# Last attention layer: the score product of a head as a 64-row tile of TensorE

**Profiler page.** One profiled execution on the slowest core, in us unless ns is written; L12 is line 12 of the kernel. 1 busy time (PEld: TensorE's weight loads), 2 busy tenths in 40 slices (PEclk: granted clock), 3 DMA queues, 4 the chain that ended last, 5 costly groups with the idle time before them and its releaser, 6 DMA issues.

```text
span 502.0 us, 10710 instructions
## 1 busy us (share of the span) xinstructions
PE 458.2 (91%) x3650; PEld 313.4 (62%) x3650; DVE 347.1 (69%) x966; ACT 314.0 (63%) x839; POOL 103.1 (21%) x114
## 2 busy tenths in 40 slices
PE   1869899989998998898988989998999999999995
PEld 0446566755765766675766756575666666666663
DVE  0276786869888967687666998888666577466671
ACT  1224777768877777787777776855566445466661
POOL 0105500005400631107211063207201045000000
PEclk9998999999999999998999999999999999999998
DMA  8800000000000000000000000000000000000000
GB/s 276 364 0 2 2 1 2 1 2 1 3 1 1 4 0 1 2 2 1 1 1 1 2 2 1 2 0 2 2 1 1 2 1 1 1 1 2 1 12 10
DMA packets 2293, 8.98 MB, mean 18 GB/s; under 512 B 320, under 2 KB 1472, under 8 KB 1984
## 3 DMA queue, kind: packets, MB, share of 16 engines
q1 hardware_dynamic: 2240, 8.30, 4.5%
HBM read 8.04 MB, written 0.26 MB: 17 GB/s over the span
## 4 chain that ended last, share of the span: by engine, by line
PE 68%; DVE 11%; issue 9%; ACT 7%; POOL 2%; DMA 1%; SPq 0%; DVEq 0%; ACTq 0%
PE ps_s L488 20%; PE ps_t L496 14%; PE ps_o L516 12%; DVE neg_max L634 4%; PE ps_o L523 3%; ACT probs L804 2%; PE ps_g L549 2%; PE ps_p L592 2%; PE ps_p L602 2%; ACT probs_t L813 2%; PE ps_g L553 1%; PE ps_g L561 1%; PE ps_g L569 1%; PE ps_g L542 1%; DMA vals<-bv_rows 1%
## 5 line engine op out<-in xcount | busy, mean ns | idle before, releaser
L496 PEld LDWEIGHTS ps_t<-w_sb,probs 128*128 128x128 f32 x912 | 112.5, 141 | 72.9 <-issue 46.8
L496 PE MATMUL ps_t<-w_sb,probs 128*128 128x128 f32 x912 | 144.0, 275 | 5.3 <-ACT probs_t L813 2.8
L804 ACT ACTIVATE probs<-biased,neg_max 128x256 f32<-128x256 f32 (+1 forms) x128 | 78.6, 614 | 82.7 <-DVE neg_max L646 81.9
L804 ACT ACTIVATE probs<-ps_s,neg_max 128x512 f32<-128x512 f32 x132 | 91.0, 689 | 61.4 <-DVE neg_max L634 60.4
L634 DVE TENSOR_REDUCE neg_max<-ps_s 128x1 f32<-128x512 f32 x132 | 88.8, 682 | 38.9 <-PE ps_s L488 38.9
L908 POOL TENSOR_SCALAR q_split_heads<-q_all,col_sb 128x256 fp32r<-128x256 f32 x56 | 51.0, 931 | 148.0 <-DVE q_split_heads L725 148.0
L654 DVE COPY probs_t<-ps_t 128x512 f32<-128x512 f32 (+1 forms) x130 | 80.1, 616 | 0.6 <-PE ps_t L496 0.2
L646 DVE CUSTOM_DVE_ANT_0 biased<-ps_s,neg_mask 128x512 f32<-128x512 f32 x64 | 44.2, 690 | 41.6 <-PE ps_s L488 41.4
L813 ACT COPY probs_t<-ps_t 128x512 f32<-128x512 f32 (+1 forms) x130 | 67.4, 518 | 4.7 <-PE ps_t L496 4.7
L516 PE MATMUL ps_o<-probs_t,vals 128*8 128x128 f32 (+2 forms) x1312 | 67.8, 280 | 1.0 <-DVE attn_high L674 0.8
L516 PEld LDWEIGHTS ps_o<-probs_t,vals 128*8 128x8 f32 (+2 forms) x1312 | 50.1, 112 | 13.9 <-issue 12.3
(11 more groups left out here) (120 smaller groups left out, 597.4 us busy)
## 6 DMA issues: line engine op xcount, KB each, us to landing
w_sb<-rest_w SPq DMA_DIRECT2D x1, 4096.0 KB, 18.2
vals<-early_w SPq DMA_DIRECT2D x1, 1344.0 KB, 8.6
ctx_sb<-ctx_t SPq DMA_DIRECT2D x1, 512.0 KB, 4.3
bv_sb<-bv_row SPq DMA_DIRECT2D x1, 512.0 KB, 18.5
w_sb<-first_w SPq DMA_DIRECT2D x1, 384.0 KB, 3.1
x<-x_t SPq DMA_DIRECT2D x1, 256.0 KB, 3.3
vals<-dist SPq DMA_DIRECT2D x1, 256.0 KB, 9.9
attn<-mask SPq DMA_DIRECT2D x1, 256.0 KB, 10.2
```

Of the source, the lines that this page charges most:

```text
L496: mm = pe.transpose(ps_t[:, u.n % 2, c * P:(c + 1) * P], probs[:, u.n % 3, c * P:(c + 1) * P], w("ident"))
L804: act.activation(probs[:, u.n % 3, 0:s.keys], src, ACT.Exp, bias=neg_max[:, u.n % 8:u.n % 8 + 1], scale=-1.0 if s.bias else 1.0, accum_out ...
```

**Old kernel.**

- measured time, median of 3: 502.65 us
- span of the profiled execution: 502.0 us
- TensorE matmul busy: 458.2 us (91%)
- VectorE busy: 347.1 us (69%)
- ScalarE busy: 314.0 us (63%)
- GpSimd busy: 103.1 us (21%)
- head cuts of GpSimd for `q_heads`, first layer with heads and last together (L906): 28 records, 25.3 us, mean 923 ns
- score products of the last layer (L488, `keys_low` and `keys_high`): 128 records of 593 ns mean, 65.4 us
- chain that ended last, by engine: PE 68%, DVE 11%, issue 9%, ACT 7%

**Reference program.**

```python
qh = (q @ Wq + bq).reshape(B, Lq, H, D)      # H = 16, D = 64
kh = (k @ Wk + bk).reshape(B, Lk, H, D)
vh = (v @ Wv + bv).reshape(B, Lk, H, D)
attn = jnp.einsum('bqhd,bkhd->bhqk', qh, kh) / sqrt(128)
attn = softmax(where(mask, -inf, attn))
out = jnp.einsum('bhqk,bkhd->bqhd', attn, vh).reshape(B, Lq, H * D)
out = layernorm(out @ Wfc + bfc + q) * gamma + beta
```

**Modification.** In the last layer the projected queries with their bias go straight into `q_heads`, two heads in 128 partitions, with no copy and no zeros. The score product of a head takes the 64 partitions that hold it, of queries and of keys, and goes to row 0 or row 64 of the array as a 64-row tile. There is still one product per unit, and the units keep their order. The waits on cut heads become waits on the two halves of the projection (heads 0 to 7, then 8 to 15).

```diff
 def q3(r):
-    return [("PE", "q3_proj", r), ("DVE", "q3_bias", r, 0), ("DVE", "q3_bias", r, 1)] + (
-        [("DVE", "q3_heads", i) for i in range(2)] if r == 0 else [])
+    return [("PE", "q3_proj", r), ("DVE", "q3_bias", r, 0), ("DVE", "q3_bias", r, 1)]
...
+                if s.layer == "3" and u.qt == 0 and u.h == H // 2:
+                    pe.wait_ge(glue, SECOND_HEADS_READY[s.b])
...
+                if s.layer == "3":
+                    rows = slice(u.h % 2 * HW, (u.h % 2 + 1) * HW)
+                    pe.matmul(ps_s[:, u.n % 2, 0:s.keys], q_heads[rows, s.b, u.h // 2, u.qt * P:(u.qt + 1) * P],
+                              keys3(u.h // 2)[rows, s.b * s.keys:(s.b + 1) * s.keys], start=True, stop=True,
+                              tile_position=(u.h % 2 * HW, 0)).then_inc(scores_ready, 1)
+                    return
...
-                elif name == "q3_heads":
-                    n = FIRST_HEADS["3"] // 2
-                    for h in range(args[0] * n, (args[0] + 1) * n):
-                        ins = dve.tensor_scalar(q_heads[:, b, h, :], q_all[:, h // 2, :], col("hm64", h % 2), None, ALU.mult)
                 elif name == "q3_bias":
-                    heads_are_cut(dve, k)
                     for i in (2 * args[1], 2 * args[1] + 1):
-                        ins = dve.tensor_scalar(q_all[:, i, :], ps_g[:, i // 2, i % 2 * SQ:(i % 2 + 1) * SQ],
+                        ins = dve.tensor_scalar(q_heads[:, b, 4 * args[0] + i, :], ps_g[:, i // 2, i % 2 * SQ:(i % 2 + 1) * SQ],
                                                 col("bq3", 4 * args[0] + i), -float(P) ** -0.5, ALU.add, ALU.mult)
...
-                elif layer == "3":
-                    ins = pool.tensor_scalar(q_heads[:, b, h, :], q_all[:, h // 2 % 4, :], col("hm64", h % 2), None, ALU.mult)
```

More of the change, by code:

```diff
@@ L216 @@
 POOL_HEADS = {}
+SECOND_HEADS_READY = {}
 _k = 0
@@ L231 @@
         _k += 1
[L232 to L236, removed]
+        if _step[1:] == ("q3_bias", 0, 1):
+            HEADS_READY[_next, _s.b] = _k
+        if _step[1:] == ("q3_bias", 1, 1):
+            SECOND_HEADS_READY[_s.b] = _k
+        if _step[-1] == 1 and _step[1] == "q_heads":
+            HEADS_READY[_next, _s.b] = _k
+            _heads = range(FIRST_HEADS[_next], H)
             POOL_AT[_t] += [(_k, _s.b, _next, _h) for _h in _heads]
@@ L486, in scores @@
                 else:
-                    k = keys3(u.h // 2) if s.layer == "3" else keys[s.layer]
+                    k = keys[s.layer]
                 pe.matmul(ps_s[:, u.n % 2, 0:s.keys], q, k[:, s.b * s.keys:(s.b + 1) * s.keys],
```

**Estimate beforehand.** The prediction took TensorE's own stream to bound the last layer. Freed work and halved rows counted zero; 64 tile visits at 0.26 us added 16.6 us to 502.65, giving 519 us, 80% range 502 to 525.

**Effect.** Change in run time: +3.9%.

The changed kernel takes 523.19 us (median of 4 runs, 522.14 to 524.07), the kernel before 503.41 us in the same comparison (4 runs, 502.25 to 504.42): ratio 1.0394, 95% interval 1.0367 to 1.0420, so +19.8 us. The profiled execution of the kernel after took 523.27 us, with a span of 521.1 us.

The account below looks back on a forecast made before the run.

Parts of the forecast that it names:

- TensorE bounds the layer, and the freed work is worth nothing: Last layer: TensorE busy 29.94 of 30.00 us, so removing 28 GpSimd and two VectorE head cuts counts as zero.
- The count of VectorE's cuts in the prediction: Head cuts the change takes off VectorE: two, counted as zero time.
- Half the rows, the same stream: Last layer's 64 score products: each still streams 512 columns in 0.86 us, so halving contracted rows gains nothing.
- The price of a visit to the tile: Each of 64 last-layer scores pays one way in and out, 0.09 + 0.17 = 0.26 us; 16.6 us in all.
- The stop of 0.09 us: Gap read at the values product: first load at 442.60, though the four transposes should end at 442.51.
- the way in: From full-array transposes into the score's 64-row tile: estimated at 0.09 us per unit.
- the way out: From the score's tile back to full-array transposes: estimated at 0.17 us, read from idle after the values product's loads.
- The way in which it would not have been slower: Row tile loads into the spare weight buffer without emptying the array; about 502 us. Chance of within 0.5%: 0.23.

**Why the prediction was right about the direction and short on the price.**

**The main cause.** Each score product on a 64-row tile stands between products of the full array, and each change of tiling (a passage between full array, 64-row tiles and tiles 64 columns wide) holds up TensorE, which is the engine that sets the time there. For two units (a unit is one head of 128 queries) the changes rise from two to six and the time from 3.88 to 4.56 us, which is 0.17 us per added change; 32 pairs x 0.68 = 21.8 us, and the last layer grew by 21.7 us (150.8 to 172.5). With the product put back on 128 rows and every other edit kept, the kernel took 503.74 us, the time before (ratio 0.9984, interval 0.9956 to 1.0011). With the pair's products made one after the other on one tile, so that four changes were left, two units took 4.21 us and the kernel 512.44 us; that order on 128 rows left the last layer at 150.6 us. The Trainium skill, TensorEngine Tiling (Array Packing), Key Properties, says that changing the tiling mode, and not just the tile, drains the engine. These runs agree: with all products on the tile at row 0 the layer took the same 172.5 us as with row 0 and row 64 in turn.

**TensorE bounds the layer, and the freed work is worth nothing.** The prediction said that only TensorE's own stream can move the end, and that the head cuts taken off GpSimd and VectorE count as zero. Right. GpSimd lost 28 instructions and 25.2 us, VectorE four instructions, and with this relief kept and the product back on 128 rows the last layer took 150.7 us, where it had taken 150.8. The count of VectorE's cuts in the prediction was that of one batch; it is four in all, with no effect on the sum.

**Half the rows, the same stream.** The prediction said that contracting over half the rows does not shorten a product. Right. When each score product was issued twice, the second one on the same tile cost 0.86 us, the 0.86 us of a product on 128 rows.

**The price of a visit to the tile.** Here the prediction fell short. It took 0.09 us in and 0.17 us out from the values product, 0.26 us per unit and 16.6 us in all, and named 519 us; the measured price is 0.34 us per unit (0.68 / 2), 21.7 us in the layer and 523.19 us in all. The stop of 0.09 us was read rightly: it came in at each of the four added changes. What the way in left out is the weight load of the score itself. In the kernel before it ran under the transposes ahead of it; on the tile it begins with its own product, and the second matmul of a score starts 0.53 us after the first and not 0.43. So the way in costs 0.09 + 0.10 = 0.19 us, not 0.09. On the way out the first of the four transposes likewise waits for its load, and the second follows it after 0.17 us and not 0.11: 0.09 + 0.06 = 0.15 us. That the prediction had 0.17 there is luck. It read it from the idle time of the load unit, in which the last product of the old tiling still streams; the same 0.17 us of idle stands in the changed kernel between the last transpose and the score, where the stop is 0.09 us.

**The way in which it would not have been slower.** It was said that a tile's weights might load into the spare buffer with the array still full, which would hide them as before. The loads show that they were not hidden: in the kernel before the first load of the transposes starts 0.42 us ahead of them, under the score; in the changed one the load unit stands still for 0.76 us and that load starts with its transpose.

**19.8 or 21.7 us.** The whole kernel lost 19.8 us by the medians, the last layer 21.7 us in the profiled pair. In that pair the layers before ended 2.6 us earlier in the changed kernel, and 1.5 us of this fall into one layer in which TensorE had the lower clock, 1.2 GHz, at 229 to 231 us in the kernel before and 2.4 GHz in the changed one. The same layer took 110.9 to 111.1 us in the three traces with the lower clock there and 109.5 us in the five without. The rest of the 2.6 us is not accounted for.

**What to carry to other kernels.**

Where TensorE is the limit, count the changes of tiling in its stream before you take a product to a smaller tile: here each cost about 0.17 us, 0.09 of it a stop and 0.06 to 0.10 a weight load that no longer runs ahead. A 64-row tile by itself saved nothing here, as the stream of columns stayed as long (0.86 us); it paid when its neighbour in the stream used the other rows. With the two heads' products issued one after the other, on rows 0 and 64, the same tiles took the kernel to 489.94 us (ratio to the kernel before 0.9723, interval 0.9692 to 0.9755) instead of 523.19.

**What the runs showed that I had not expected.**

The loss of the early weight loads was not in my sum: at each change of tiling the first load of the new one began with its product, which cost 0.10 us for a score product and 0.06 us for a 128x128 transpose, together 0.32 of the 0.68 us that two units lost. And two 64-row products on different rows hid one of the two entirely: issued one after the other, the pair took 1.06 us up to the transposes, one alone 1.05, the pair on one tile 1.91. The Trainium skill, TensorE: Matmul & The Clock Gate, Part 3: Packing small matmuls — row/col tiling, says that tiles on different row groups overlap in the array; the trace with the pair on rows 0 and 64 agrees, in fp32. With the pair so overlapped, the next wait in the stream is for VectorE: the values product then starts 0.13 us later behind the transposes than with both products on one tile.
